# Attention on one core: the first dots one step earlier, and the mixing handed over by bank

## The diff under test

The dots of group 0 are issued in step 3 and no longer in step 4, their squares in step 4 and no longer in step 5. The semaphore `mixed` counts banks in place of steps: TensorE waits for the exponentials of one bank before it mixes into it, and VectorE reduces a bank when that bank is mixed.

```diff
@@ sync: image
-                sp.wait_ge(mixed, NQ * (2 * i + b))
+                sp.wait_ge(mixed, 2 * NQ * (2 * i + b))
@@ gpsimd: relay
-                pool.wait_ge(mixed, atleast0(NQ * (g - 1)))
+                pool.wait_ge(mixed, atleast0(2 * NQ * (g - 1)))
@@ tensor: mix
-                pe.wait_ge(exp_done, 2 * n)
-                pe.sem_inc(fence)
                 for s in range(2):
+                    pe.wait_ge(exp_done, atleast0(2 * n + s - 1))
+                    pe.sem_inc(fence)
                     for u in range(2):
                         rows, to = HALF_ROWS * s, HALF_ROWS * u
                         last = nc.tensor.matmul(mix_ps[s][to:to + HALF_ROWS, 0:2 * N], mix_w[rows:rows + HALF_ROWS, :],
                                                 by_query[b][rows:rows + HALF_ROWS, 2 * q + u, :], start=True, stop=True)
-                last.then_inc(mixed, 1)
+                    last.then_inc(mixed, 1)
@@ tensor: image
-                    if q >= 4 and exists(*after(i, b, 2)):
-                        dots(*after(i, b, 2), q - 4)
+                    if q in (3, 5) and exists(*after(i, b, 2)):
+                        dots(*after(i, b, 2), q // 4)
@@ scalar: image
-                    if q == 5 and exists(*after(i, b, 2)):
+                    if q == 4 and exists(*after(i, b, 2)):
                         squares(*after(i, b, 2), 0)
@@ vector: lows
-                dve.wait_ge(mixed, n + 1)
                 for s in range(2):
+                    dve.wait_ge(mixed, 2 * n + s + 1)
                     nc.vector.tensor_reduce(low[q % 2][:, s, :], mix_ps[s][:, 0:2 * N].rearrange("p (c n) -> p c n", c=2),
                                             AX_X, ALU.min).then_inc(lows_done, 1)
```

## The computation

```
qgr = jnp.linalg.qr(q, mode='reduced')[0]
kgr = jnp.linalg.qr(k, mode='reduced')[0]
dots = jnp.einsum('bhnd,bhmd->bhnm', qgr, kgr)
attn_g = dots * dots * grassman_scale
cat = jnp.concatenate([attn_g, attn_g], axis=1)
mixed = jnp.einsum('oc,bcnm->bonm', conv_w, cat) + conv_b[None, :, None, None]
attn = jax.nn.softmax(mixed, axis=-1)
out = jnp.einsum('bhnm,bhmd->bhnd', attn, v)
```

## Baseline

| | |
|---|---|
| median of 3 runs (lowest, highest) | 3155.83 us (3153.45, 3162.53) |
| the profiled execution: its time, its span | 3153.07 us, 3151.3 us |
| PE, PEld busy | 2587.6 us (82%), 1522.8 us (48%) |
| DVE, ACT, POOL busy | 2309.1 us (73%), 1914.4 us (61%), 985.1 us (31%) |
| 1400 to 2400 us, all attention: PE, DVE, ACT, POOL busy | 964.27, 724.93, 780.18, 694.27 us |
| granted TensorE clock there | 1.00 (2.4 GHz) |

### Its profile

How to read it: one execution, slowest core, us unless ns; L and a number is a source line. 1 busy time by engine, 2 the same in 40 slices (tenths; PEclk the granted TensorE clock), 3 DMA queues, 4 the chain that set the end, 5 groups by cost and what they waited for, 6 DMA issues and landing times. The chain is left out here.

```text
span 3151.3 us, 84107 instructions
## 1 busy us (share of the span) xinstructions
PE 2587.6 (82%) x28296; PEld 1522.8 (48%) x28296; DVE 2309.1 (73%) x4462; ACT 1914.4 (61%) x3844; POOL 985.1 (31%) x1739
## 2 busy tenths in 40 slices
PE   7888888579999001799999999999999995787776
PEld 3344444257777000455555555555555553454554
DVE  7999999744444693577777777777777774788888
ACT  5565665323333001677777777777777772777776
POOL 0000000000000003576667667766766670000000
PEclk9888888689999555899999999999999996898888
DMA  2222222134444402687778777777777761122222
GB/s 70 62 66 64 64 67 61 44 96 131 134 129 127 56 0 64 140 174 167 165 167 169 167 165 173 165 165 165 173 167 165 169 159 54 50 82 69 73 68 75
DMA packets 342564, 356.26 MB, mean 113 GB/s; under 512 B 191180, under 2 KB 274221, under 8 KB 342383
## 3 DMA queue, kind: packets, MB, share of 16 engines
q0 software_dynamic: 125920, 180.22, 25.9%
q1 hardware_dynamic: 176414, 164.15, 19.2%
q10 hardware_dynamic: 40176, 11.21, 1.6%
HBM read 114.51 MB, written 71.96 MB: 59 GB/s over the span
## 5 line engine op out<-in xcount | busy, mean ns | idle before, releaser
L1165 POOL DMA_DIRECT2D d_by_query<-d_by_head x1536 | 884.8, 585 | 420.8 <-ACT d_by_head L1349 384.7
L1425 DVE TENSOR_REDUCE d_low<-d_mix_ps 128x2 f32<-128x456 f32 x768 | 449.7, 627 | 408.0 <-PE d_mix_ps L1228 408.0
L1357 ACT ACTIVATE d_prob<-d_mix_ps,d_low 128x228 f32<-128x228 f32 x1536 | 567.1, 452 | 252.9 <-DVE d_low L1425 252.9
L1435 DVE COPY d_prob_t<-d_turn_ps 128x480 f32<-128x480 f32 x768 | 465.0, 647 | 0.8 <-PE d_turn_ps L1242 0.8
L1228 PE MATMUL d_mix_ps<-d_by_query,d_mix_w 64*64 64x456 f32 x3072 | 384.7, 569 | 65.3 <-ACT d_prob L1357 61.8
L1349 ACT ACTIVATE d_by_head<-d_dots_ps 120x1368 f32<-120x1368 f32 x256 | 336.0, 1312 | 52.3 <-PE d_dots_ps L1213 47.9
L1635 PE MATMUL e_hid_ps<-e_part,e_w1q 96*128 96x384 bf16 x1368 | 290.0, 359 | 82.4 <-DVE e_part L1788 82.4
L1242 PEld LDWEIGHTS d_turn_ps<-d_ident,d_prob 60*128 60x128 f32 x6144 | 220.9, 138 | 277.7 <-issue 277.7
L1213 PE MATMUL d_dots_ps<-d_k_on,d_q_on 16*120 16x228 f32 x3072 | 272.8, 383 | 9.0 <-issue 5.8
L1242 PE MATMUL d_turn_ps<-d_ident,d_prob 60*128 60x60 f32 x6144 | 272.2, 228 | 0.9 <-DVE d_prob_t L1435 0.9
L1200 PE MATMUL d_dots_ps<-d_qk_t,d_rinv_wide 32*32 32x228 f32 x3072 | 83.3, 368 | 213.1 <-DVE d_mix_w L1418 210.1
(11 more groups left out here) (168 smaller groups left out, 4195.5 us busy)
## 6 DMA issues: line engine op xcount, KB each, us to landing
d_by_query<-d_by_head POOLq DMA_DIRECT2D x1536, 106.9 KB, 5.1
s_qk_t<-b_qk_t SPq DMA_DIRECT2D x64, 342.0 KB, 3.0
d_qk_t<-s_qk_t SPq DMA_DIRECT2D x64, 342.0 KB, 3.3
a_window<-windows SPq DMA_DIRECT2D x49, 306.0 KB, 2.9
a_patch_t<-patches_t SPq DMA_DIRECT2D x49, 256.0 KB, 3.0
e_h<-s_h SPq DMA_DIRECT2D x38, 288.0 KB, 3.5
e_h_again<-s_h SPq DMA_DIRECT2D x38, 288.0 KB, 3.0
out<-e_res POOLq DMA_DIRECT2D x38, 288.0 KB, 3.3
```

Of the source, the lines that this page charges most:

```text
L1165: pool.dma_start(by_query[b][to:to + HG * (SUB - 1) + 1:HG], by_head[k][SLOTS * SUB * s:SLOTS * SUB * (s + 1), slot, :]).then_inc(relayed[ ...
L1357: last = nc.scalar.activation(prob[q % 2][s][:, c, 0:N], mix_ps[s][:, N * c:N * c + N], ACT.Exp, scale=-1.0, bias=low[q % 2][:, s, c:c + 1])
L1425: nc.vector.tensor_reduce(low[q % 2][:, s, :], mix_ps[s][:, 0:2 * N].rearrange("p (c n) -> p c n", c=2), AX_X, ALU.min).then_inc(lows_done, 1)
L1435: nc.vector.tensor_copy(prob_t[b][:, :, :, at:at + 4 * SUB], view(turn_ps[u][:], [4 * SUB * H, 2], [4 * SUB, H], [1, 4 * SUB]))\
```

## Forecast, written ahead of the run

Bound by the ring in steps 0 to 3 and PE's work in step 4: 0.27 plus 0.5 less 0.1 to 0.2, net 0.6 to 0.7 us an image, times 64 38 to 45 us; 3115 us, range 3090 to 3175.

## Measured

Faster: a run takes 1.5% less time than it did.

| | before | after |
|---|---|---|
| median (lowest to highest) | 3156.15 us (3153.45 to 3162.53), 4 runs | 3109.81 us (3102.92 to 3120.71), 4 runs |
| ratio, 95% interval | | 0.985 (0.982 to 0.988) |
| the profiled execution: time, span | 3153.07, 3151.3 us | 3120.71, 3118.2 us |
| one image in the middle of the attention | 21.16 us | 20.46 us |

The change takes 46 us off. Times 64 images, the 0.70 us of one image make 45 us. The image shown is no exception: counted from step 0 to step 0, each of the images 11 to 54 takes 21.15 to 21.17 us before and 20.44 to 20.48 us after.

The account below looks back on a forecast made before the run.

Parts of the forecast that it names:

- the ring: Attention steps 0 to 3: mixing, reduction, exponentials and back to mixing set each step's length, about 3.34 us.
- The move of the dots: Attention steps 3 and 4: step 4 falls to 3.33 us, step 3 takes 4.03 us; 0.27 us an image back.
- The limits: Attention: steps 0 to 3 last a ring's length, about 3.34 us each; step 4 is PE's own work, 4.30 us.
- the idle 0.26 us: Attention steps 0 to 3: time PE still idles in a step as long as the ring.
- The handover, in sum: Steps 0 and 1 of the attention fall to about 3.1 us each, which gives 0.5 us an image.
- The handover, direction by direction: Mixing: first half no longer waits for the last 0.74 us of exponentials; reductions gain little, both banks finishing nearly together.
- The waits and increments: Six more wait-and-increment pairs on PE cost 0.02 to 0.04 us each, 0.1 to 0.2 us in all.
- The way to a slower kernel: Mixing: increment between halves holds the second back, 1.00 becomes about 1.75 us; kernel near 3380 us; one chance in four.

## Looking back

### Why the prediction was right on the time and wrong on one step

The prediction was 3115 us, range 3090 to 3175 us; measured were 3109.81 us. Its 0.6 to 0.7 us an image came out at 0.70.

The main cause of the measured gain: the mixing is handed over by bank in both directions. TensorE's matmul side (PE) waits for the exponentials of one bank only, and VectorE reduces each bank as soon as it is mixed. So the length of the ring from mixing over reduction and exponentials back to mixing (3.34 us) no longer sets the length of the steps, and PE, which idled 0.26 to 0.28 us in steps 0 and 1, is kept at work. With the dots left where they were, this handover alone took 33 us off the kernel (3125.66 against 3158.64 us); per image it was 20.71 against 21.16 us, which times 64 is 29 us. The move of the dots is the smaller part: alone it took 15.6 us off (20.89 us an image). The two together take 20.46 us an image.

- The limits. The prediction had steps 0 to 3 bound by the ring and step 4 by PE's own work. Both hold: after the move alone, PE still waited for the exponentials at the start of steps 1 and 2, and step 4 fell from 4.30 to 3.35 us. Only the idle 0.26 us that it gave to such a step is not in all four: in step 2 PE was busy 3.34 of 3.34 us, and the ring ended just then.
- The move of the dots. It said 4.03 us for step 3, 3.33 us for step 4 and 0.27 us an image back. Measured were 4.03, 3.32 and, with the move alone, 0.27 us. The dots filled the time in which PE waited at the end of step 3; the same work in step 4 had only made it longer.
- The handover, in sum. It said 3.1 us for each of the steps 0 and 1, and 0.5 us an image. Measured were 3.02 and 3.30 us, and 0.43 us. The second half of the mixing of step 1 still starts 0.3 us late, behind the exponentials of step 0, where the prediction allowed 0.1 us for each of the two steps. The steps from 2 on have 3.3 us of PE work and more, so the wait doesn't come back in them.
- The handover, direction by direction. Here a step failed. The prediction put the gain down to the first half of the mixing no longer waiting for the last exponentials, and held that to start the reductions by bank gains little, as both banks end nearly together. With TensorE's wait by bank and the reductions behind both banks, the kernel took 3143.8 us, no less than with the dots moved alone (3143.1 us). Both banks end together only where neither waits. Where the second half is late by 0.3 us, a reduction that waits for it starts 1.33 us after the mixing in place of 1.03, the exponentials come 0.3 us later, and the next second half is late again. Each bank needs a ring of its own: first half, first reduction, first exponentials, first half. Handed over at both ends, that ring is 1.03 + 0.66 + 0.74 + 0.14 = 2.6 us (the start of the reduction, the start of the exponentials, half of them, the release), below PE's 3.0 us of work. Closed at one end it passes through the second bank and is 3.3 us again. The other direction alone, the reductions by bank and TensorE's wait for both banks, did no better: 3155.5 us.
- The waits and increments. It counted 0.1 to 0.2 us an image for six more pairs of a wait and an increment on PE, an estimate with no row behind it. In the changed kernel no cost shows: a mixing that isn't held takes 1.00 us as before. Where TensorE waits for both banks and has the second pair besides, a held mixing takes 1.13 us, 0.13 more, and that kernel took 3155.5 us.
- The way to a slower kernel, to which it gave one chance in four: that the increment between the halves of the mixing holds the second back until the first has streamed, for 1.75 us a mixing and some 3380 us in all. It doesn't: 1.00 us. (The 1.0 us an image that this case set off as freed is also more than the 0.27 and 0.5 us of its own sum.) The page of the Trainium skill "TensorE: Matmul & The Clock Gate", section "The mechanism", says that matmuls in different tiles of the array overlap. This case's trace agrees, and shows that a satisfied wait and increment between them doesn't end it: eight records of 567 ns on average in 1.00 us, against 565 ns before.

The estimate of 0.6 to 0.7 us an image thus holds two errors that partly cancel: it gave the handover 0.5 us where it brought 0.43, and took 0.1 to 0.2 us off for pairs whose cost doesn't show. That the time came so close is luck to that extent, and the four runs of the changed kernel alone lie 18 us apart.

### What to carry to other kernels

When two halves of a buffer are handed round a ring of engines, split the handover at every station or at none. Here one wait for both halves closed the ring at its full length: against 3143.1 us with neither direction split, splitting one alone gained nothing (3143.8 us) or lost (3155.5 us), and splitting both took the kernel to 3109.8 us. Put engine work that is free to move into the step in which that engine waits, and price it by that wait, not by its length: here 0.97 us of dots moved one step gave 0.27 us. After such a change a wait may be hidden in the middle of a group that counts as busy, so look at the length of the group's instances and not at the idle time before it.

### What the runs showed of the hardware

- A wait and increment between two pairs of matmuls on disjoint tiles showed no cost where the first pair had not been held by a wait (1.00 us a mixing, as without them), and 0.13 us where the first pair had itself been released by a wait (1.13 us, where a mixing held in the same way without them took 1.00).
- Near the beginning of the attention PE stood still for 2.97 us within a group of transposes, without a wait, and the same mixing then took 1.80 us in place of 1.00 at a lower granted clock. The step with the halt lasted 8.2 us in place of 4.0 and the next one 5.4 in place of 3.3. The two kernels with one direction of the handover have a step of 9.3 and 7.2 us at the same place, the one with the dots moved alone 5.2 us in place of 4.0, the one with the handover alone 4.3 us in place of 3.5, and the kernel before has none; what makes it is not shown. The profiled execution of the changed kernel gained 36 us between its first and last mixing in place of 45. The two slow steps, 6.3 us, are the largest piece of that seen; the waits for the transfers of the squares, 8.6 us in place of 3.4, are another.
